# Splitting a VectorE block at its wait for ScalarE, and evicting merge banks one by one

### What is the reference?

```python
# layer 0 feed-forward (A, B: rank 16; scale = max|W| / 127)
Wq = clip(round(W / scale), -128, 127) * scale
y  = x @ Wq.T + b + 2.0 * (x @ A.T) @ B.T        # once for W_fc, once for W_proj

# layer 1 time mixing
xk, xv, xr = [x * mix + shift(x) * (1 - mix) for mix in (mix_k, mix_v, mix_r)]
k, v, r = xk @ Wk.T, xv @ Wv.T, xr @ Wr.T
w = -exp(time_decay)
# linear recurrence over time, written without the running maximum:
#   a[t] = exp(w) * a[t-1] + exp(k[t]) * v[t]
#   b[t] = exp(w) * b[t-1] + exp(k[t])
# y[t] = (a[t-1] + exp(u + k[t]) v[t]) / (b[t-1] + exp(u + k[t]))
out = (sigmoid(r) * y) @ Wo.T
```

### Which lines change?

In the time mixing, `v1` becomes two bodies. The first, `v1a`, has the decay row EWB and the products EKV; it waits for `ev1a` of this step and for `sdiv` of the step before, whose input and scratch it overwrites. The second has the rest, from the scans on, and waits for `ev2` as `v1` did. In the merge for W_fc, ScalarE evicts each 512-column bank in a body of its own, once it is made, where before it evicted two banks in one body behind the second.

```diff
--- before.py
+++ after.py
@@ -825,8 +825,6 @@
                      ["ar0", "ar1"], issue_eng="gpsimd")
         ali = [0]
 
-        sgr = []
-
         def merge_chunk(kk, c, dst, bs_ap, a_hbm, qv_tok, first, evac,
                         bs_tok, merged):
             asl, atok = aring.load(ali[0],
@@ -848,20 +846,12 @@
                                  stop=True)
                         t.mark()
                     k.T(abm)
-                    sgr.append((b, dgr, kk, 2 * c + h))
-                    if h == 1:
-                        k.dep(["scalar"], ["tensor"])
-                        def mev(s, pair=tuple(sgr)):
-                            for b2, d2, _, _ in pair:
-                                s.activation(d2, PB[b2][:], AF.Copy)
-                            tok = ("scalar", s.mark())
-                            for b2, _, _, _ in pair:
-                                banks[b2] = tok
-                        k.S(mev)
-                        stok = ("scalar", k.snap("scalar"))
-                        for _, _, kk2, g2 in sgr:
-                            merged[(kk2, g2)] = stok
-                        del sgr[:]
+                    k.dep(["scalar"], ["tensor"])
+                    def mev(s, b=b, dgr=dgr):
+                        s.activation(dgr, PB[b][:], AF.Copy)
+                        banks[b] = ("scalar", s.mark())
+                    k.S(mev)
+                    merged[(kk, 2 * c + h)] = ("scalar", k.snap("scalar"))
                 else:
                     k.dep(["tensor"], at=at)
                     def abm2(t, b=b, bgr=bgr, asl=asl):
@@ -1082,6 +1072,7 @@
         rh_done = {}
         rw_done = {}
         v1_done = {}
+        rd_done = {}
         v2_done = {}
         g1_done = {}
         for th in range(2):
@@ -1201,8 +1192,8 @@
                         banks[b + i] = tok
                 k.S(ev2)
                 tb_tok = ("scalar", k.snap("scalar"))
-                k.dep(["vector"], at=tmax(ek_tok, tb_tok, prev(g1_done, 1)))
-                def v1(v, m=m, th=th, a=a, p=p):
+                k.dep(["vector"], at=tmax(ek_tok, prev(rd_done, 1)))
+                def v1a(v, m=m, a=a, p=p):
                     v.tensor_scalar(EWB[:], EX[0][:, 0:TH], 0.0,
                                     DRV[:, 32 + m:33 + m], OP.mult, OP.add)
                     for nh in range(NHH):
@@ -1210,7 +1201,9 @@
                         v.tensor_mul(EKV[:, s2], EKBp[p][:, s2],
                                      PB[a + NHH + nh][:])
                         banks[a + NHH + nh] = ("vector", v.mark())
-                    v.wait("vector", k.ch["vector"].val)
+                k.V(v1a)
+                k.dep(["vector"], at=tmax(tb_tok, prev(g1_done, 1)))
+                def v1(v, m=m, th=th, a=a, p=p):
                     ia = 0.0 if th == 0 else CARA[:, m:m + 1]
                     v.tensor_tensor_scan(ALPHA, EWB, EKV, ia,
                                          OP.mult, OP.add)
@@ -1252,6 +1245,7 @@
                     s.mark()
                 k.S(sdiv)
                 rd_tok = ("scalar", k.snap("scalar"))
+                rd_done[(th, m)] = rd_tok
                 at = tmax(rd_tok)
                 if th == 1:
                     at = tmax(rd_tok, xhb_free[0], xhb_free[1],
```

### What does the profiler show before the change?

How to read it: one execution, slowest core, us unless ns; L and a number is a source line. 1 busy time by engine, 2 the same in 40 slices (tenths; PEclk the granted TensorE clock), 3 DMA queues, 4 the chain that set the end, 5 groups by cost and what they waited for, 6 DMA issues and landing times.

```text
span 2918.2 us, 18362 instructions; the slowest of 8 cores (2884.5 to 2918.2 us)
## 1 busy us (share of the span) xinstructions
PE 1347.0 (46%) x4868; PEld 481.3 (16%) x4868; DVE 1464.6 (50%) x1702; ACT 609.0 (21%) x722; POOL 272.9 (9%) x219
## 2 busy tenths in 40 slices
PE   3144444004044804978888530255055545123984
PEld 0011110000000300333333200122022211001331
DVE  3866667888899996101010137654855411035321
ACT  0023330000154400040303000045034300350023
POOL 0300000220310001000000002400300000222000
PEclk9997775555555955989999755688577777556997
DMA  7223330230033330101010561100100033823025
GB/s 188 87 80 114 111 117 26 80 122 15 17 109 109 102 107 13 42 17 51 8 58 1 104 166 43 43 0 0 36 7 1 18 99 94 170 72 101 1 76 148
DMA packets 73843, 200.95 MB, mean 69 GB/s; under 512 B 9440, under 2 KB 9440, under 8 KB 70928
## 3 DMA queue, kind: packets, MB, share of 16 engines
q1 hardware_dynamic: 59952, 165.76, 18.5%
q0 software_dynamic: 11776, 19.34, 4.4%
q10 hardware_dynamic: 2016, 14.68, 1.3%
HBM read 179.24 MB, written 39.85 MB: 75 GB/s over the span
## 4 chain that ended last, share of the span: by engine, by line
DVE 37%; PE 23%; DMA 18%; ACT 10%; issue 9%; POOL 1%; DVEq 1%; SPq 1%; ACTq 0%; POOLq 0%
PE PB L38 23%; DVE X L38 9%; DVE SC L38 9%; DMA SC<-SP 7%; DVE E L38 7%; DVE AT L38 4%; ACT L38 4%; DMA E<-SP 4%; DVE XB L38 3%; DVE H L38 3%; DMA E<-WPRT 2%; DVE MX L38 2%; ACT SC L38 2%; ACT X L38 2%; DMA SMT<-SM 1%
## 5 line engine op out<-in xcount | busy, mean ns | idle before, releaser
L38 ACT ACT_TABLE_LOAD x217 | 278.4, 1283 | 2293.7 <-PE PB L38 1005.8
L38 PE MATMUL PB<-XB,X 128*128 128x512 bf16 x1280 | 297.1, 391 | 137.1 <-POOL XB L38 61.9
L38 PE MATMUL PB<-XB,H 128*128 128x512 bf16 x896 | 231.9, 418 | 259.6 <-DVE X L38 154.6
L38 PE MATMUL PB<-E,H 128*128 128x512 bf16 x1152 | 277.5, 406 | 64.0 <-DVE X L38 45.4
L38 PE MATMUL PB<-X,H 128*128 128x512 bf16 x512 | 143.3, 449 | 325.1 <-ACT SC L38 118.1
L38 DVE TENSOR_SCALAR AT<-PB,QS,SMT 128x512 f32<-128x512 f32 x32 | 25.9, 810 | 463.8 <-PE PB L38 341.6
L38 PE MATMUL PB<-SC,ONESB 128*128 128x512 bf16 x256 | 129.6, 608 | 163.8 <-DVE SC L38 136.9
L38 PEld LDWEIGHTS PB<-XB,X 128*128 128x128 bf16 x1280 | 124.6, 100 | 310.0 <-issue 177.6
L38 PEld LDWEIGHTS PB<-XB,H 128*128 128x128 bf16 x896 | 90.6, 105 | 401.3 <-issue 325.9
L38 PEld LDWEIGHTS PB<-E,H 128*128 128x128 bf16 x1152 | 117.6, 103 | 223.9 <-issue 107.0
L38 PE MATMUL PB<-H,X 128*128 128x512 bf16 x512 | 125.8, 403 | 38.1 <-ACT X L38 28.6
(11 more groups left out here) (136 smaller groups left out, 1910.7 us busy)
## 6 DMA issues: line engine op xcount, KB each, us to landing
AT<-WFCT SPq DMA_DIRECT2D x32, 512.0 KB, 3.9
E<-WFCT SPq DMA_DIRECT2D x32, 512.0 KB, 4.0
SC<-WPRT SPq DMA_DIRECT2D x32, 512.0 KB, 3.7
SC<-SP SPq DMA_DIRECT2D x64, 256.0 KB, 3.4
E<-SP SPq DMA_DIRECT2D x56, 256.0 KB, 4.3
AT<-SP SPq DMA_DIRECT2D x24, 512.0 KB, 3.6
E<-SP SPq DMA_DIRECT2D x24, 512.0 KB, 3.6
X<-XT SPq DMA_DIRECT2D x2, 4096.0 KB, 29.5
```

Source lines behind the costliest of these rows:

```text
L38: ins = f(*args, **kw)
```

### How long did it take before?

| | |
|---|---|
| median of 3 runs | 2920.65 us (2918.55 to 2921.76) |
| profiled execution: time / span of its slowest core | 2919.71 / 2918.2 us |
| spans of the 8 cores | 2884.5 to 2918.2 us |
| TensorE matmul / VectorE / ScalarE / GpSimd busy | 1347.0 / 1464.6 / 609.0 / 272.9 us |
| ScalarE table loads | 217, 278.4 us |
| chain that ended last | VectorE 37%, TensorE 23%, DMA 18%, ScalarE 10%, issue 9% |
| one step m, 1947.98 to 1970.19 us | 22.21 us; TensorE 13.15, VectorE 11.59, ScalarE 10.69 busy |

### What happened to the run time?

The kernel now needs 1.0% less time.

| | before | after |
|---|---|---|
| median of 10 runs each | 2921.21 us | 2889.58 us |
| ratio, with its 95% interval | | 0.990 (0.9876 to 0.9924) |
| spans of the 8 cores, profiled execution | 2884.5 to 2918.2 us | 2861.2 to 2893.1 us |
| table loads on ScalarE | 217, 278.4 us | 249, 319.5 us |

The kernel is 31.6 us faster, 1.0%. The forecast was 2888 us.

The account below looks back on a forecast made before the run. The prediction took the time-mixing loop to be bound by a ring of waits between ScalarE and VectorE, with no engine full. From 2920.65 us it took 33 us for the loop and 0 for the merge: 2888 us, range 2877 to 2899.

Parts of the forecast that it names:

- one serial ring: Second time-mixing layer's loop over m: each step is a 22.2 us ring of waits between ScalarE and VectorE, no engine full.
- the early start: Time-mixing loop: decay row and products start after the first exponential, saving 2.06 us a step, 16 steps, 33 us.
- TensorE wouldn't take it back: Time-mixing loop: TensorE had waited 9.48 us for its banks, with products over 5 us ahead of use, so the gain stays.
- the merge half counts for nothing: Merge: splitting ScalarE's evictions counted as 0 us; if on the path after all, it cancels the loop's gain, 2929 us.
- up to 41 us more of table loads on ScalarE: Merge: 32 more loads of 1.28 us, one ahead of each evicting body, up to 41 us of ScalarE time.
- ScalarE still keeps pace with VectorE: Merge: a chunk would cost ScalarE about 3.7 us of VectorE's 4.92 us.
- TensorE idles for VectorE behind the merge: Behind the merge: TensorE idles 88.70 us for VectorE's quantization, so a later end of its block would cost nothing.

### Why was the prediction right?

**The size of the gain.** The prediction took each step of the time-mixing loop as one serial ring, in which VectorE and ScalarE wait for each other in turn and nothing else sets the time: three VectorE instructions, 2.06 us from the start of the first to the start of the scans, that stood behind the last of three exponentials though they need only the first, times 16 steps, 33 us. That is the main cause of the measured gain: the step went from 22.22 to 20.15 us, 2.07 us x 16 = 33.1 us, and the kernel from 2921.21 to 2889.58 us, 31.6 us, ratio 0.990 (0.9876 to 0.9924). That interval is about 7 us wide to each side, so it is partly luck that the totals agree so closely; the step is what confirms the sum. From the first to the last scan of the loop, 15 steps, the mean of the eight cores went from 415.2 to 384.8 us. With the loop half alone the step was 20.15 us too and the ratio 0.9869 (0.9822 to 0.9916). The profile after shows it in the idle times of VectorE: 6.55 us ahead of the decay row became 1.34 us there and 3.25 us ahead of the scans, with the three instructions between.

**That it is the early start.** With VectorE's block in two bodies that both wait for the third exponential, the step was 22.22 us and the ratio 1.0023 (0.9976 to 1.007). The block boundary is neither gain nor cost that can be read. With the wait moved still further, to the one instruction that reads the third exponential, the step fell to 17.01 us and the ratio to 0.9714 (0.9668 to 0.976). Of VectorE's idle 3.25 us, 3.14 us a step were won.

**That TensorE wouldn't take it back.** The prediction said that TensorE's products are made over 5 us before ScalarE's first exponential reads them. For this change it was enough: TensorE still idles 6.68 us before the products of a step, 9.48 before. But not every step has that margin, and the prediction didn't work out how it shrinks. It was 5.4 us in one step of before and 4.6 us in the next, whose products took 9.54 us in place of 8.66 (granted clock 0.70 in place of 0.81); after the change it was 2.5 us (1944.95 to 1947.41), for each us taken off the ring takes one of it. With 5.2 us in all taken off, the products (8.75 us) end 0.2 us before their reader on the slowest core, and on a core with a granted clock of 0.75 through the second half the reader waits for them and the step is 18.2 us in place of 17.1.

**That the merge half counts for nothing.** The prediction expected up to 41 us more of table loads on ScalarE and put their effect at 0, because ScalarE still keeps pace with VectorE and TensorE idles for VectorE behind the merge. The half adds 32 table loads, 217 to 249, of 1.28 us each: in the trace a load stands at the head of each evicting body, even from one Copy to the next. ScalarE needs 3.76 us for a chunk (3.7 were estimated) and VectorE's quantization 4.92 us. The merge half alone gave a ratio of 1.0001 (0.9973 to 1.003). Even with four loads in a chunk, where ScalarE did fall behind and TensorE's block started 81 us later, the ratio was 1.0011 (0.9975 to 1.0048), for further on TensorE had idled 88.70 us before the change, until VectorE had quantized W_proj, and here still idled 10.22 us. The earlier eviction of the first bank brought nothing either: from the first product of the merge for W_fc to the last of that for W_proj the eight cores took 370.8 us on the mean before, 371.2 us with the whole change and 371.4 us with the merge half alone, where single cores differ by 2.7 us among themselves. No share of more than about 1 us shows there.

**The price and the number of the loads.** The mean of the 249 loads is 1283 ns. The Trainium skill ("ScalarE: Activation LUTs", What ACT_TABLE_LOAD costs) gives a load 1283 ns, and with a drain 2.66 us for a switch to a different set. The trace agrees on the load. Beside the loads of the merge stands no drain: the one that starts at 920.06 us is followed by its activation at 921.36 us, and the next load starts at 922.09 us, 0.13 us behind that activation. But these loads stand between calls of the same function, Copy, and so are no switches; what a switch costs, no run here shows. Counting switches would have given none in the merge, where the trace has 64 loads.

**Why the gap and not the busy share pointed to the gain.** The Trainium skill ("Perfetto Trace Analysis", Optimization Strategy) says to find the gaps of the engine to be optimized and what each waits for, then to make these dependencies start sooner. In this loop no engine passes six tenths of a step before the change, so no engine is the contended one by its busy share; the number came from the gap and its releaser: 6.55 us idle, ended by the third exponential, in front of 2.06 us of work that needs the first.

### What carries over to other kernels?

Where two engines hand work to and fro and neither is full, ask of every idle gap which of the awaited results the next instruction reads; what needs only the first goes in front of the wait for the last, and what was taken off the ring here came back nearly one for one (2.07 us for 2.06, then 3.14 us for 3.25), times the steps. Put a wait at the reader and not at the head of a block: the first move was worth 1.0% here, the full one 2.9%. Then look at how far ahead the third engine ends, at the lowest clock that a core shows, for there this gain ends first. And work added to one engine costs nothing as long as the engine behind it then idles for a third: here TensorE idled 88.70 us for VectorE's quantization, and 78 us of it were used up with no change in the time.

### What did the runs show that was not expected?

- In the kernel with the wait at its reader the cores parted within one loop: a granted clock of 0.75 on cores 4 and 5 and 0.89 to 0.91 on the other six in the same 127 us, with TensorE busy 99 us on the former and 89 to 94 us on the latter. Why, no run tells.
- A body of ScalarE with one 256-column activation costs 1.28 us for its load and 0.38 us for its work, so with four bodies a chunk kept ScalarE busy for 6.6 us, with one body for both banks for 2.4 us.
